# Deformable sampling in groups of four tiles, tap by tap, with corner sums in PSUM

### What is the reference?

```python
def deform_conv(x, dy, dx, w):            # x: (4, 256, 64, 64), w: (256, 256, 3, 3)
    py = hh - 1 + ki + dy                 # one position for each pixel and each of the 9 taps
    px = ww - 1 + kj + dx
    sampled = bilinear_sample(x, py, px)  # v00*(wy0*wx0) + v01*(wy0*wx1) + v10*(wy1*wx0) + v11*(wy1*wx1)
    return jnp.einsum('nckhw,ock->nohw', sampled, w.reshape(256, 256, 9))

dy1, dx1 = build_offset(conv2d(x, w_tm1), conv2d(x, w_tr1))
out = relu(group_norm(deform_conv(x, dy1, dx1, w_dc1), g1, be1, 32))
dy2, dx2 = build_offset(conv2d(out, w_tm2), conv2d(out, w_tr2))
out = group_norm(deform_conv(out, dy2, dx2, w_dc2), g2, be2, 32)   # then residual, relu
...   # attention, grouped paths and a running average along the sequence follow
```

### What was edited?

The order of the items becomes tap by tap inside a group of four tiles (36 items). `cols` becomes a ring of three steps, each one tap of four tiles, and a step is multiplied by four products of 512 columns, one behind each of the following transposes. ScalarE's weighed corner 0 and the sums of corners 1 and 2 stand in a ring of four half banks of PSUM; corner 3 writes the result to SBUF. `turn_x` shares one bank with the offset products in exchange. The patch ring grows from 12 to 16, with one semaphore for two gathers. The index arithmetic is cut into 15 single operations, each behind an item pair of its own. The weights are loaded in three parts, and the borders of three of the four tables are written from GpSimd's queue.

```diff
-GROUP_TILES = 2
+GROUP_TILES = 4
 GROUP = GROUP_TILES * P
 NGROUP = PIX // GROUP
 GS = GROUP_TILES * TAPS
-PAIRS = GS // 2
 PHASE = NTILE * TAPS
-PRING = 12
+PRING = 16
+ARING = 4
 BRING = 6
+CRING = 3
...
-ALIGN_AT = (158, 222)
-POS_AT = (172, 175, 178, 181, 236, 239, 242, 245)
-IDX_AT = (186, 256, 258, 260)
+ALIGN_AT = (130, 214)
+POS_AT = (140, 142, 144, 146, 222, 224, 226, 228)
+IDX_AT = (152, 232, 234, 236, 238, 240, 242, 244, 246, 248, 250, 252, 254, 256, 258)
...
+def item(J):
+
+    q, jl = divmod(J, PHASE)
+    gl, r = divmod(jl, GS)
+    return q, GROUP_TILES * gl + r % GROUP_TILES, r // GROUP_TILES
...
-        cols = sb("cols", [P, 2, GS, CH, P])
+        cols = sb("cols", [P, CRING, CH, GROUP])
...
-        tbank, obank, turnbank, partbank = bank[0:2], bank[2:4], bank[4:6], bank[6]
+        tbank, obank, partbank = bank[0:2], bank[2:4], bank[6]
         posbank = gnbank = bank[7]
+        acc = [bank[4 + i // 2][:, C * (i % 2):C * (i % 2) + C] for i in range(ARING)]
+
+        def turnbank(K, i):
+
+            return bank[4 + i] if K < NCHK else bank[6]
...
+        def write_border(eng, b):
+            t = table[b][0:CELLS, :].rearrange("(y x) n -> y x n", y=H + 2)
+            eng.dma_start(table[b][(H + 1) * PITCH:CELLS + 1, :], zero[0:PITCH + 1, 0:CELL]).then_inc(s_border[min(b, 1)], 16)
+            for col in (0, W + 1):
+                eng.dma_start(t[0:H + 1, col, :], zero[0:H + 1, 0:CELL]).then_inc(s_border[min(b, 1)], 16)
+            eng.dma_start(t[0, 1:1 + W, 0:C], zero[0:W, 0:C]).then_inc(s_border[min(b, 1)], 16)
+            eng.dma_start(t[H, 1:1 + W, C:CELL], zero[0:W, 0:C]).then_inc(s_border[min(b, 1)], 16)
...
+            def load_wdc(l, i):
+
+                if l:
+                    sp.wait_ge(s_cv, STEPS // 2 - TAPS + 3 * (i + 1))
+                sp.dma_start(wdc_sb[:, :, 3 * i:3 * i + 3, :].rearrange("p h k o -> p h (k o)"),
+                             wdc[l].rearrange("(h p) m -> p h m", p=P)[:, :, 3 * C * i:3 * C * (i + 1)]).then_inc(s_w[i], 16)
...
-            pool.wait_ge(s_border, 16 * 5 * B)
+            pool.wait_ge(s_zero, 2)
+            for b in range(1, B):
+                write_border(pool, b)
...
                     nc.gpsimd.indirect_dma_start(
                         out=patch[:, J % PRING, :], out_offset=None, in_=table[b],
-                        in_offset=bass.IndirectOffsetOnAxis(ap=idx[:, q % 2, jl // TAPS, jl % TAPS:jl % TAPS + 1], axis=0),
-                    ).then_inc(s_gat[J % PRING], 16)
+                        in_offset=bass.IndirectOffsetOnAxis(ap=idx[:, q % 2, t, k:k + 1], axis=0),
+                    ).then_inc(s_gat[J // 2 % (PRING // 2)], 16)
...
             def weigh(J):
-                q, jl = divmod(J, PHASE)
-                if jl == 0:
+                q, t, k = item(J)
+                if J % PHASE == 0:
                     act.wait_ge(s_idx, q + 1)
-                act.wait_ge(s_gat[J % PRING], 16 * (J // PRING + 1))
-                if J >= BRING:
-                    act.wait_ge(s_tr, J + 1 - BRING)
-                nc.scalar.activation(blend[:, J % BRING, :], patch[:, J % PRING, 0:C], ACT.Copy,
-                                     scale=wgt[:, q % 2, jl // TAPS, jl % TAPS, 0:1]).then_inc(s_mul, 1)
+                if J % 2 == 0:
+                    act.wait_ge(s_gat[J // 2 % (PRING // 2)], 16 * 2 * (J // PRING + 1))
+                    if J >= ARING:
+                        act.wait_ge(s_blend, J + 2 - ARING)
+                nc.scalar.activation(acc[J % ARING], patch[:, J % PRING, 0:C], ACT.Copy,
+                                     scale=wgt[:, q % 2, t, k, 0:1]).then_inc(s_mul, 1)
 
             def empty(p):
 
-                g, jj = divmod(2 * p, GS)
+                S, i = divmod(p, 2)
                 act.wait_ge(s_tr, 2 * p + 2)
-                if jj == 0 and g >= 2:
-                    act.wait_ge(s_cv, 2 * (g - 1))
-                nc.scalar.activation(cols[:, g % 2, jj:jj + 2, :, :].rearrange("p j h n -> p (j h n)"),
-                                     tbank[p % 2][:, :], ACT.Copy).then_inc(s_cols, 1)
+                if i == 0 and S >= CRING:
+                    act.wait_ge(s_cv, S - CRING + 1)
+                nc.scalar.activation(cols[:, S % CRING, :, 2 * P * i:2 * P * (i + 1)],
+                                     tbank[p % 2][:, :].rearrange("p (h n) -> p h n", h=CH), ACT.Copy).then_inc(s_cols, 1)
...
-            def conv(g, oh, steps):
-                q = g // NGROUP
-                for s in steps:
-                    k, h = s // CH, s % CH
-                    if s == 0:
-                        if oh == 0:
-                            pe.wait_ge(s_w, 16 * (q // B + 1))
-                            pe.wait_ge(s_cols, PAIRS * (g + 1))
-                        if g:
-                            pe.wait_ge(s_oev, 2 * (g - 1) + oh + 1)
-                    mm = nc.tensor.matmul(obank[oh][:, 0:GROUP].rearrange("p (t n) -> p t n", t=GROUP_TILES),
-                                          wdc_sb[:, h, k, oh * P:(oh + 1) * P],
-                                          cols[:, g % 2, k:k + TAPS + 1:TAPS, h, :], start=(s == 0), stop=(s == GS - 1))
-                    if s == GS - 1:
-                        mm.then_inc(s_cv, 1)
+            def conv(S, m):
+
+                g, k = divmod(S, TAPS)
+                oh, h = divmod(m, CH)
+                if m == 0:
+                    pe.wait_ge(s_w[k // 3], 16 * (g // NGROUP // B + 1))
+                    pe.wait_ge(s_cols, 2 * (S + 1))
+                if k == 0 and h == 0 and g:
+                    pe.wait_ge(s_oev, 2 * (g - 1) + oh + 1)
+                mm = nc.tensor.matmul(obank[oh][:, :], wdc_sb[:, h, k, oh * P:(oh + 1) * P], cols[:, S % CRING, h, :],
+                                      start=(k == 0 and h == 0), stop=(k == TAPS - 1 and h == CH - 1))
+                if m == CH - 1 and k == TAPS - 1:
+                    mm.then_inc(s_half, 1)
+                if m == 2 * CH - 1:
+                    mm.then_inc(s_cv, 1)
...
                     turn(J)
-                    if 5 <= jj < 17 and g:
-                        oh, s0 = (jj - 5) // 6, 3 * ((jj - 5) % 6)
-                        conv(g - 1, oh, range(s0, s0 + 3))
-                    if q and jl == GS + 7:
+                    if J >= 5:
+                        conv(*divmod(J - 5, GROUP_TILES))
...
                 for corner in (1, 2, 3):
                     for i in range(2):
-                        q, jl = divmod(J + i, PHASE)
+                        q, t, k = item(J + i)
                         if corner == 1:
-                            dve.wait_ge(s_mul, J + i + 1)
+                            dve.wait_ge(s_mul, J + 2)
                         else:
                             dve.wait_ge(s_st, 2 * J + 2 * (corner - 2) + i + 1)
-                        acc = blend[:, (J + i) % BRING, :]
+                        if corner == 3 and J + i >= BRING:
+                            dve.wait_ge(s_tr, J + i + 1 - BRING)
+                        so_far = acc[(J + i) % ARING]
                         nc.vector.scalar_tensor_tensor(
-                            out=acc, in0=patch[:, (J + i) % PRING, corner * C:(corner + 1) * C],
-                            scalar=wgt[:, q % 2, jl // TAPS, jl % TAPS, corner:corner + 1], in1=acc,
+                            out=blend[:, (J + i) % BRING, :] if corner == 3 else so_far,
+                            in0=patch[:, (J + i) % PRING, corner * C:(corner + 1) * C],
+                            scalar=wgt[:, q % 2, t, k, corner:corner + 1], in1=so_far,
                             op0=ALU.mult, op1=ALU.add).then_inc(s_blend if corner == 3 else s_st, 1)
...
+            def step(ins):
+                steps[0] += 1
+                ins.then_inc(s_dv, 1)
...
+                dve.wait_ge(s_dv, steps[0])
+                if stage == 2:
                     dve.wait_ge(s_pr, 2 * n + 2)
-                    link(nc.vector.tensor_scalar(flat(pos), flat(pos), -1.0, float(H), ALU.max, ALU.min))
-                    link(nc.vector.tensor_copy(flat(posi), flat(pos)))
-                    link(nc.vector.tensor_copy(flat(low), flat(posi)))
-                if stage == 2:
-                    link(nc.vector.tensor_tensor(flat(over), flat(low), flat(pos), ALU.is_gt))
-                    link(nc.vector.tensor_tensor(flat(low), flat(low), flat(over), ALU.subtract))
-                    link(nc.vector.tensor_tensor(flat(pos), flat(pos), flat(low), ALU.subtract))
-                    link(nc.vector.tensor_scalar(flat(over), flat(pos), -1.0, 1.0, ALU.mult, ALU.add))
+                    step(nc.vector.tensor_scalar(flat(pos), flat(pos), -1.0, float(H), ALU.max, ALU.min))
                 if stage == 3:
-                    for c, wx in enumerate((over, pos)):
-                        for r, wy in enumerate((over, pos)):
-                            nc.vector.tensor_tensor(wgt[:, n % 2, :, :, 2 * c + r], wy[:, :, 0:TAPS],
```

(142 more changed lines are left out.)

15 lines of the change are left out of this document (7 added, 8 removed).

### Where does the old version spend its time?

One profiled execution on the slowest core, in us unless ns is written; L12 is line 12 of the kernel. 1 busy time (PEld: TensorE's weight loads), 2 busy tenths in 40 slices (PEclk: granted clock), 3 DMA queues, 4 the chain that ended last, 5 costly groups with the idle time before them and its releaser, 6 DMA issues. The chain is left out here.

```text
span 6418.4 us, 75294 instructions
## 1 busy us (share of the span) xinstructions
PE 4994.3 (78%) x22925; PEld 3703.5 (58%) x22966; DVE 4901.4 (76%) x9409; ACT 3000.6 (47%) x5403; POOL 3735.8 (58%) x2844
## 2 busy tenths in 40 slices
PE   4888888888888888888888879798897965666630
PEld 2766666666666666667667668677674751222210
DVE  2878878878787788788789857575665247999988
ACT  2545545545555555545545543333332243555553
POOL 2767767767767777777777820101111027999963
PEclk6999989988988899899999999899999998999975
DMA  7999999999999999999999960312304032111101
GB/s 241 398 368 344 378 382 347 382 364 349 371 366 356 379 350 391 374 349 394 367 353 390 354 225 1 131 37 95 106 23 156 1 80 68 51 50 49 49 23 82
DMA packets 526002, 1535.88 MB, mean 239 GB/s; under 512 B 54886, under 2 KB 156518, under 8 KB 521210
## 3 DMA queue, kind: packets, MB, share of 16 engines
q0 software_dynamic: 340992, 1241.67, 50.5%
q1 hardware_dynamic: 184666, 289.97, 14.0%
HBM read 1358.18 MB, written 166.16 MB: 237 GB/s over the span
## 5 line engine op out<-in xcount | busy, mean ns | idle before, releaser
L510 DVE SCALAR_TENSOR_TENSOR blend<-patch,wgt,blend 128x256 f32<-128x256 f32 x6912 | 2837.7, 478 | 648.9 <-ACT blend L284 626.7
L268 POOL DMA_INDIRECT patch<-table,idx x2304 | 2707.8, 1175 | 1026.8 <-issue 502.5
L408 PE MATMUL bank<-cols,wdc_sb 128*128 128x256 f32 x9216 | 2432.9, 404 | 8.6 <-DMA wdc_sb<-wdc 7.8
L408 PEld LDWEIGHTS bank<-cols,wdc_sb 128*128 128x128 f32 x9216 | 1761.7, 205 | 208.1 <-DMA wdc_sb<-wdc 8.1
L284 ACT ACTIVATE blend<-patch,wgt 128x256 f32<-128x256 f32 x2304 | 1138.3, 506 | 1119.8 <-DMA patch<-table,idx 1103.3
L394 PE MATMUL bank<-ident,blend 128*128 128x128 f32 x4608 | 927.8, 299 | 566.6 <-DVE blend L510 520.3
L394 PEld LDWEIGHTS bank<-ident,blend 128*128 128x128 f32 x4608 | 609.3, 150 | 914.1 <-DVE blend L510 736.5
L293 ACT ACTIVATE cols<-bank 128x512 f32<-128x512 f32 x1152 | 675.0, 586 | 452.7 <-PE bank L394 450.6
L1598 POOL TENSOR_TENSOR acc<-tmpg,acc 128x1024 f32<-128x1024 f32 x320 | 759.2, 2414 | 103.9 <-ACT tmpg L1564 103.6
L1642 DVE SCALAR_TENSOR_TENSOR total<-vslot,total 128x1024 f32 (+1 forms) x672 | 762.3, 1208 | 30.0 <-DMA total<-x 29.3
L1524 PE MATMUL vslot<-yv,wl 128*128 128x512 bf16 x1318 | 423.3, 403 | 203.8 <-DVE total L1642 146.6
(11 more groups left out here) (206 smaller groups left out, 5471.1 us busy)
## 6 DMA issues: line engine op xcount, KB each, us to landing
table<-turned SPq DMA_DIRECT2D x256, 256.0 KB, 10.6
patch<-table,idx POOLq DMA_INDIRECT x2304, 8.4
raw<-kept SPq DMA_DIRECT2D x256, 128.0 KB, 5.8
x<-xr POOLq DMA_DIRECT2D x64, 512.0 KB, 4.3
yv<-parts SPq DMA_DIRECT2D x384, 64.0 KB
xin<-x SPq DMA_DIRECT2D x32, 512.0 KB, 9.1
xin<-raw SPq DMA_DIRECT2D x32, 512.0 KB, 9.1
xr<-raw SPq DMA_DIRECT2D x32, 512.0 KB, 5.6
```

The costliest lines, as they stand in the source:

```text
L268: nc.gpsimd.indirect_dma_start(out=patch[:, J % PRING, :], out_offset=None, in_=table[b], in_offset=bass.IndirectOffsetOnAxis(ap=idx[:, q ...
L408: mm = nc.tensor.matmul(obank[oh][:, 0:GROUP].rearrange("p (t n) -> p t n", t=GROUP_TILES), wdc_sb[:, h, k, oh * P:(oh + 1) * P], cols[:, ...
L510: nc.vector.scalar_tensor_tensor(out=acc, in0=patch[:, (J + i) % PRING, corner * C:(corner + 1) * C], scalar=wgt[:, q % 2, jl // TAPS, jl ...
```

### How fast was the old version?

| what | before |
|---|---|
| median of 3 runs | 6435.73 us (6413.21 to 6441.43) |
| profiled execution, time | 6420.18 us |
| its span | 6418.4 us |
| PE busy | 4994.3 us (78%) |
| DVE (VectorE) busy | 4901.4 us (76%) |
| POOL (GpSimd) busy | 3735.8 us (58%) |
| ACT (ScalarE) busy | 3000.6 us (47%) |
| gathers | 2304, queue q0: 1241.67 MB, 50.5% of 16 engines' span |
| other DMAs | queue q1: 289.97 MB, 14.0% |

### What did the forecast say?

The gathers were taken to bound the kernel where the change acts, partly through starved queues. 6,436 less 195 us for the items and 10 us for start and end gave about 6,230 us, 8 times in 10 between 6,080 and 6,410.

### Did it help?

New time over old: 0.9691, so faster.

The changed kernel takes 6232.51 us (median of 4 runs, 6230.42 to 6235.76) against 6435.19 us before (4 runs, 6413.21 to 6441.43): a ratio of 0.9691, 95% interval 0.9668 to 0.9715, 203 us less.

A forecast was written before the change was run, and what follows sets the result against it.

The forecast's parts named there:

- starved queues: In the gathers: a 6.82 us issue inside 24 back-to-back DVE additions drops the DMA share to 0.53 at 157 GB/s.
- the 390 us: Over 2,304 items: ceiling if each took 1.43 us at 410 GB/s all the time instead of 1.60 us.
- The half: Over the items: about half of the ceiling gained, 0.085 us for each item, 195 us.
- the other half: Over the items: the rest of the 390 us ceiling stays, because the bytes gathered stay the same.
- The three reasons: In the items: spread index arithmetic, 16 patches and a PSUM operand, expected to stop DVE holding POOL up; 195 us.
- The chain it read: After index arithmetic: DVE backlog, 24 back-to-back additions, one gather issue of 6.82 us, DMA share down to 0.53.
- 10 us for the shorter start and the end: Fewer borders before the first table, a few us; last whole-group product, 19 us, mostly gone; 10 us taken for both.
- The wide products: PE's 512-column products: perhaps 10% less than 2,432.9 us, but PE isn't the limit.
- The way to the slower side: PSUM additions take 500 ns, ScalarE and DVE wait for each other: about 6,570 us; slower by over 0.5%: 0.11.
- its 1.66 us: On the slower side: DVE's time for an item with 500 ns additions and waits in the ring of four sums.

### Why was the prediction right, and what it missed?

**The main cause.** The kernel is faster because VectorE's additions no longer read two operands from SBUF. That shows in one edit: on the same four-tile code with 12 patches in flight and bursts of index operations, moving the running sums from SBUF to PSUM took the kernel from 6,410 to 6,253 us, and the mean gather issue on GpSimd from 1,132 to 941 ns; 68 issues lasted over 2 us with the sums in SBUF, none with the sums in PSUM. In the full changed kernel moving them back to SBUF cost 107 us, and issues lasted up to 17.57 us, in the one looked at to the end of an unbroken run of VectorE's additions, while the DMA queues ran down to 129 GB/s. With every addition reading the sum from PSUM and writing to SBUF the issues stayed at 950 ns, so it is the second SBUF read that counts. The page "SBUF — State Buffer" of the Trainium skill, section "Who interferes with whom", says that a VectorE instruction with two SBUF inputs contends with a GpSimd instruction that reads SBUF, and that one with at most one SBUF input, outside the two-port modes, does not. A gather takes its indices from SBUF, so by that rule its issue can be held up (that the indices are the read in question is inferred); the measured 950 ns with the sums in PSUM and 1,146 ns with the sums in SBUF agree.

**What bounds the block.** The prediction said that the gathers bound it, and that starved queues keep them from their best rate of 410 GB/s. That held: the DMA share rose from 0.98 to 1.02 and the rate from 366 to 390 GB/s over 500 us, with VectorE and TensorE at 418 and 430 of 500 us.

**The size.** It took half of the 390 us between 366 and 410 GB/s, 195 us. From the first gather to the last addition 207 us were saved (3639.4 to 3432.3). The half was a judgement, not worked out, so that it was met within 12 us is in part luck. The reason that the prediction gave for the other half, that the bytes gathered stay the same, says nothing of the rate at which they move. In the changed kernel 20 of the 40 slices of 37.5 us between 1100 and 2600 us move 405 to 412 GB/s, with other transfers in up to 21.4% of the engines' time, and 7 move only 333 to 349. Six of these 7 hold 8 or 9 issues of the small copies within the tile `partal` (48 KB each, part of preparing the next phase), and the seventh comes right behind such copies. Only 2 other slices hold so many (382 and 395 GB/s). These nine slices make some 60% of what the 40 lack to 410 GB/s. So the rest of the gap goes for the larger part with these copies, and no longer with long gather issues; that the copies cause it is not shown, as none was taken away.

**The three reasons it gave.** It named the spread index arithmetic, 16 patches in flight and the PSUM operand side by side. Only the last one is needed. Without the deeper ring the kernel took 6,232 us, with the index operations in bursts 6,234 us: nothing lost in either. With both undone it took 6,253 us, so together they are worth about 21 us beside PSUM sums, and 71 us beside SBUF sums (6,410 against 6,339 us). The chain it read was index arithmetic, backlog, held-up issue, starved queues. Its last links were right. Its first is only one occasion of the third: with the sums in SBUF, 16 patches in flight and the index operations spread, 125 issues still lasted over 2 us, more than the 68 with 12 patches and bursts. And it is harmless once the third is gone.

**Ahead of the sampling and behind it.** It put 10 us for the shorter start and the end without the products of a whole group, although it had worked out 19 us, most of it to be saved, for the end alone. Measured were 11.2 us to the first gather and 15.4 us at the end, 27 us together: this term was too small, as the start alone gave what was set for both.

**What it left out.** It summed only the changed block and took the rest as it was. The loop of the grouped-path stage, whose code the change doesn't touch, became 40 us longer (838.3 to 878.4 us). The place of VectorE's code explains it: 148 tiny memsets ahead of that loop gave the 40 us back (837.7 us) and took the kernel to 6,187 us, and the packets of instructions fetched in 700 us of the loop went from 32 to 7, against 6 in the kernel before. That the memsets act by the place and not by the short delay they add rests on these packets; another number of them was not tried. So it is luck that 6,230 was met so closely: in the traces the block gave 234 us instead of 205, and a term of about -44 us was missing, 190 us in all; the remaining 13 us up to the 203 us between the medians are the distance of the two profiled executions from their medians.

**The new order and the wide products.** With sums in SBUF, 12 patches and bursts, the new code was 38 us faster from the first gather to the last addition than the kernel before, which the prediction had no term for; what of the new order, the shared semaphores or the wide products does that was not taken apart. The wide products, which were to save perhaps 10% of TensorE's 2,433 us, saved 1% (2,405 us). TensorE is not the limit, so that cost nothing.

**The rivals.** The way to the slower side, additions of 500 ns with a PSUM operand, did not come: 421 against 411 ns, and VectorE's idle time in front of the additions fell from 649 to 521 us. Its working was also too short: three additions of 500 ns and the 0.06 us of VectorE's other work in an item (403 us for 312 items, less three times 411 ns) make 1.56 us, below the 1.60 us of an item before; the 0.1 us up to its 1.66 us were put down to waits without a number. The granted clock of TensorE rose too, from 0.89 to 0.98 of its upper level of 2.4 GHz over 500 us in the middle; but with the sums in SBUF it was 0.97 there and the kernel 107 us slower, so the clock is not the cause. Why it rose was not looked into.

### What carries over to other kernels?

Where GpSimd issues indirect DMAs and the queues must stay full, look at the longest issues and not only at the mean, and lay them beside VectorE: if they fall into unbroken runs of VectorE work with two SBUF inputs, move one of the operands to PSUM, before making rings deeper or smoothing the schedule. Measure parts of such a change in both directions, alone and undone alone, since remedies for the same starvation stand in for one another. And compare the stages that a change does not touch: a loop later in the program can gain or lose by the length of the code ahead of it, here 40 of 838 us.

### What did the runs show of the hardware?

- A gather issue on GpSimd can be held until an unbroken run of VectorE instructions with two SBUF inputs ends: 17.57 us at most with 16 patches in flight, across some 40 additions, and 10.44 us in the kernel before with 12. It was never over 1.48 us where VectorE reads one of its two inputs from PSUM, also when it writes to SBUF. A held issue does not always last to the end of the run: of the 12 issues over 8 us in the kernel before, 6 ended within 1.1 us of a pause of VectorE and 6 while it still worked. In the case shown it feeds itself, since VectorE goes on as long as it has patches, and stops only once the held-up gathers are missing (8.68 us idle behind the 17.57 us).
- An addition of 128x256 with the running sum in PSUM takes 483 ns, as in SBUF (480 ns in the run with the sums back in SBUF); ScalarE's weighing takes 472 ns into PSUM and 499 ns into SBUF (all medians).
- The place of a loop's code matters: the same VectorE loop took 838 us or 878 to 883 us. The 148 instructions were chosen so that the loop stands as in the kernel before, modulo 256 instructions, and the 32 packets fetched in 700 us became 7. The page "Advanced Engine Details and Errata" of the Trainium skill, section "ISA Cache", states a cache of only two lines with 256 instructions each; the traces agree with it in that the extra time comes with extra fetches and went with the place modulo 256. Other distances were not tried, so that 256 is the period is not shown.
